# One attention stage, its score banks and the order of its TensorE work regrouped

### Which function is being tuned?

```python
x = L0_attn_x                                  # (8, 1024, 512) float32
xn = layernorm(x)
qkv = einsum('bld,ed->ble', xn, W_qkv).reshape(b, 3, H, L, D_H)     # H = 16 heads of 32
Q, K, V = qkv[:, 0], qkv[:, 1], qkv[:, 2]
scores = einsum('bhqd,bhkd->bhqk', Q, K) * D_H ** -0.5
attn = softmax(scores, axis=-1)
out = einsum('bhqk,bhkd->bhqd', attn, V)       # then transposed to (b, L, 512) and times W_o
x = x + attention(xn) + ffn(xn)                # ffn: two layers of ternary weights with a gelu
```

### What does the change do?

The eight PSUM banks are divided anew: three banks of one head each for the scores, three for the X tiles. Scores, exponents and their semaphores go by one head (64 steps in a group) in place of two heads (32 steps). Scores and X tiles rotate over their three banks; the last of a group goes to bank 1, and `bank_free` gives for each step the earlier step whose reader must be done. TensorE's order in a unit becomes S X S X S, D where there is one, O, X S X. The waits of the other engines are recounted. The number of matmuls, maxima and additions stays, and ScalarE has four exponents of 512 columns in a unit in place of two of 1024.

```diff
@@ -651,6 +651,7 @@
 
 DEN_STEPS = KT_N - POOLED + 1
 X_LATE = 13
+PER_GROUP = 2 * KT_N * HG
 
 
 COLLECT = {5: (1, 1), 13: (0, 0)}
@@ -689,8 +690,8 @@
         nm = sb("negated_maxima", [P, HG * KT_N])
         rows = sb("maxima_rows", [HG * KT_N, 2, P], F16)
         ones = sb("unit_rows", [2, HG * L], F16)
-        psX = ctx.enter_context(nc.psum_tensor("scores_for_maxima", [P, 2, BANK], F32))
-        psS = ctx.enter_context(nc.psum_tensor("scores", [P, 2, 2, BANK], F32))
+        psX = ctx.enter_context(nc.psum_tensor("scores_for_maxima", [P, 3, BANK], F32))
+        psS = ctx.enter_context(nc.psum_tensor("scores", [P, 3, BANK], F32))
         psO = ctx.enter_context(nc.psum_tensor("outputs", [P, BANK], F32))
         psM = ctx.enter_context(nc.psum_tensor("misc", [P, BANK], F32))
         qk_loaded = [[sem(f"qk_loaded{k}{h}") for h in range(HG)] for k in range(2)]
@@ -707,6 +708,21 @@
         ot_stored = [sem("ot_stored0"), sem("ot_stored1")]
         block = ctx.enter_context(nc.Block())
 
+        def bank(k):
+
+            return 1 if k == PER_GROUP - 1 else k % 3
+
+        def bank_free(g, k):
+
+            before = {0: 4, 1: 2, 2: 4, PER_GROUP - 1: 2}.get(k, 3)
+            return lin(g, PER_GROUP, k - before + 1)
+
+        def scored(g, c):
+
+            if isinstance(g, int):
+                return PER_GROUP * g + c
+            return (g[0] * 2) * (g[1] * PER_GROUP // 2) + (g[2] * PER_GROUP + c)
+
         def slot(g, n):
             return g % n if isinstance(g, int) else g[2] % n
 
@@ -753,7 +769,7 @@
         def _(sp):
             def load_qk(n, h):
                 rows_of = flat[batch(n)]
-                wait(sp, s_full, lin(n, 2 * UNITS, -3 * 2 * UNITS))
+                wait(sp, s_full, lin(n, PER_GROUP, -3 * PER_GROUP))
                 for dst, section, begin in ((kT, H * L * wide, 0), (qT, 0, DH)):
                     first = section + (slot(n, 4) * HG + h) * L * wide + begin
                     sp.dma_start_transpose(dst[:, slot(n, 4), h, :],
@@ -833,7 +849,7 @@
             def add(g, hf, j):
                 if j == 1:
                     wait(pool, d_full, lin(g, 2, hf - 1))
-                pool.wait_ge(exp_done, lin(g, 2 * UNITS, 2 * (8 * hf + j) + 2))
+                pool.wait_ge(exp_done, lin(g, PER_GROUP, HG * (8 * hf + j + 1)))
                 if j > 1:
                     pool.wait_ge(added, lin(g, 2 * (POOLED - 1), (POOLED - 1) * hf + j - 1))
                 nc.gpsimd.tensor_tensor(acc[:, hf], pr[:, 0] if j == 1 else acc[:, hf], pr[:, j],
@@ -858,9 +874,9 @@
 
         @block.scalar
         def _(act):
-            def exp(g, w, hp):
-                act.wait_ge(s_full, lin(g, 2 * UNITS, 2 * w + hp + 1))
-                if hp == 0:
+            def exp(g, w, h):
+                act.wait_ge(s_full, lin(g, PER_GROUP, HG * w + h + 1))
+                if h == 0:
 
                     j, q = w % 8, w // 8 - 1
                     wait(act, pv_done, lin(g, UNITS, w - 7))
@@ -868,7 +884,7 @@
                         wait(act, added, lin(g, 2 * (POOLED - 1), (POOLED - 1) * q + max(j, 1)))
                     else:
                         wait(act, d_full, lin(g, 2, q + 1))
-                nc.scalar.activation(pr[:, w % 8, 2 * hp:2 * hp + 2, :], psS[:, hp], ACT.Exp,
+                nc.scalar.activation(pr[:, w % 8, h, :], psS[:, bank(HG * w + h), :], ACT.Exp,
                                      scale=keep["scal"]["escale"]).then_inc(exp_done, 1)
 
             def out_raw(g, hf):
@@ -885,10 +901,10 @@
                 if not exists(g):
                     return
                 for w in units:
-                    exp(g, w, 0)
-                    if due(DEN_OUT, g, w):
-                        denominators(*due(DEN_OUT, g, w))
-                    exp(g, w, 1)
+                    for h in range(HG):
+                        exp(g, w, h)
+                        if h == 0 and due(DEN_OUT, g, w):
+                            denominators(*due(DEN_OUT, g, w))
                     if w == 0 and exists(shift(g, -1)):
                         out_raw(shift(g, -1), 1)
                     if w == 8:
@@ -901,14 +917,14 @@
         @block.vector
         def _(dve):
             def maximum(n, r):
-                dve.wait_ge(x_full, lin(n, per_head * HG, r + 1))
+                dve.wait_ge(x_full, lin(n, PER_GROUP, r + 1))
                 h, t, kh = r // per_head, r % per_head // 2, r % 2
                 if r == 0:
                     wait(dve, nm_ready, lin(n, 1, -1))
-                nc.vector.tensor_reduce(mx[:, slot(n, 2), h, t, kh:kh + 1], psX[:, r % 2, :], axis=AX.X, op=ALU.max).then_inc(max_done, 1)
+                nc.vector.tensor_reduce(mx[:, slot(n, 2), h, t, kh:kh + 1], psX[:, bank(r), :], axis=AX.X, op=ALU.max).then_inc(max_done, 1)
 
             def negate(n):
-                dve.wait_ge(max_done, lin(n, per_head * HG, per_head * HG))
+                dve.wait_ge(max_done, lin(n, PER_GROUP, PER_GROUP))
                 wait(dve, a_full, lin(n, 1))
                 nc.vector.tensor_reduce(nm[:], mx[:, slot(n, 2)].rearrange("p h t k -> p (h t) k"), axis=AX.X, op=ALU.max,
                                         negate=True).then_inc(nm_ready, 1)
@@ -944,22 +960,19 @@
 
         @block.tensor
         def _(pe):
-            def scores(g, w, hp):
+            def scores(g, w, h):
                 hf, i = divmod(w, KT_N)
-                wait(pe, exp_done, lin(g, 2 * UNITS, 2 * w + hp - 1))
-                if w == 0 and hp == 0:
+                wait(pe, exp_done, scored(g, bank_free(0, HG * w + h)))
+                if w == 0 and h == 0:
                     pe.wait_ge(aug_loaded, lin(g, 32, 32))
                     pe.wait_ge(ones_loaded[slot(g, 2)], turn(g, 16) + 16)
-                for k in range(2):
-                    h = 2 * hp + k
-                    last = nc.tensor.matmul(psS[:, hp, k, :], kT[0:AUG, slot(g, 4), h, i:L:KT_N],
-                                            qT[0:AUG, slot(g, 4), h, hf * BANK:(hf + 1) * BANK], start=True, stop=True)
-                last.then_inc(s_full, 1)
+                nc.tensor.matmul(psS[:, bank(HG * w + h), :], kT[0:AUG, slot(g, 4), h, i:L:KT_N],
+                                 qT[0:AUG, slot(g, 4), h, hf * BANK:(hf + 1) * BANK], start=True, stop=True).then_inc(s_full, 1)
 
             def outputs(g, w):
 
                 hf, i = divmod(w, KT_N)
-                pe.wait_ge(exp_done, lin(g, 2 * UNITS, 2 * w + 2))
+                pe.wait_ge(exp_done, lin(g, PER_GROUP, HG * (w + 1)))
                 if w == 0:
                     pe.wait_ge(v_loaded[slot(g, 2)], turn(g, 16) + 16)
                 if i == 0:
@@ -973,8 +986,8 @@
                 h, t, kh = r // per_head, r % per_head // 2, r % 2
                 if r % per_head == 0:
                     pe.wait_ge(qk_loaded[slot(n, 2)][h], turn(n, 32) + 32)
-                wait(pe, max_done, lin(n, per_head * HG, r - 1))
-                nc.tensor.matmul(psX[:, r % 2, :], qT[0:STACK, slot(n, 4), h, t * P:(t + 1) * P],
+                wait(pe, max_done, bank_free(n, r))
+                nc.tensor.matmul(psX[:, bank(r), :], qT[0:STACK, slot(n, 4), h, t * P:(t + 1) * P],
                                  kT[0:STACK, slot(n, 4), h, kh * BANK:(kh + 1) * BANK], start=True, stop=True).then_inc(x_full, 1)
 
             def maxima_rows(g):
@@ -987,7 +1000,7 @@
             def denominators(g, hf, k):
 
                 if k == 0:
-                    pe.wait_ge(exp_done, lin(g, 2 * UNITS, UNITS * (hf + 1)))
+                    pe.wait_ge(exp_done, lin(g, PER_GROUP, HG * KT_N * (hf + 1)))
                     if hf == 0:
                         wait(pe, d_out, lin(g, 2))
                     elif isinstance(g, int) and g == GROUPS - 1:
@@ -1007,22 +1020,21 @@
                 for w in units:
                     x = maxima(g, w)
                     prev = (g, w - 1) if w else (shift(g, -1), UNITS - 1)
-                    if exists(g):
-                        scores(g, w, 0)
-                    if x[0]:
-                        max_scores(*x[0])
-                    if exists(g):
-                        scores(g, w, 1)
-                    if x[1]:
-                        max_scores(*x[1])
+                    for k, h in enumerate((0, 1, 2)):
+                        if exists(g):
+                            scores(g, w, h)
+                        if x[k] and k < 2:
+                            max_scores(*x[k])
                     if due(DEN, g, w):
                         denominators(*due(DEN, g, w))
                     if w == ROWS_AT and exists(shift(g, 1)):
                         maxima_rows(g)
+                    if exists(g) and exists(prev[0]):
+                        outputs(*prev)
                     if x[2]:
                         max_scores(*x[2])
-                    if exists(g) and exists(prev[0]):
-                        outputs(*prev)
+                    if exists(g):
+                        scores(g, w, 3)
```

### What does the profiler show before the change?

One profiled execution on the slowest core, in us unless ns is written; L12 is line 12 of the kernel. 1 busy time (PEld: TensorE's weight loads), 2 busy tenths in 40 slices (PEclk: granted clock), 3 DMA queues, 4 the chain that ended last, 5 costly groups with the idle time before them and its releaser, 6 DMA issues. The chain is left out here.

```text
span 3719.1 us, 54043 instructions
## 1 busy us (share of the span) xinstructions
PE 3449.2 (93%) x17648; PEld 1429.0 (38%) x17648; DVE 2407.9 (65%) x3431; ACT 1838.2 (49%) x1922; POOL 2062.9 (55%) x705
## 2 busy tenths in 40 slices
PE   3999999999999999979999999999999999999587
PEld 2444444444444444423333333333333333332366
DVE  6666666666666666667777777777777777774111
ACT  3444444444444444306666666666666666667211
POOL 0322223333332232208888888888888888889422
PEclk7999999999999999969999999999999999999799
DMA  4122222222222222232223223223223323220365
GB/s 158 69 74 91 74 91 74 91 74 91 70 91 71 86 73 87 68 80 61 68 64 74 68 62 77 67 60 79 65 62 79 65 62 71 68 66 28 128 228 201
DMA packets 376012, 308.26 MB, mean 83 GB/s; under 512 B 300672, under 2 KB 317056, under 8 KB 365440
## 3 DMA queue, kind: packets, MB, share of 16 engines
q1 hardware_dynamic: 375744, 304.69, 29.1%
HBM read 96.99 MB, written 139.46 MB: 64 GB/s over the span
## 5 line engine op out<-in xcount | busy, mean ns | idle before, releaser
L908 DVE TENSOR_REDUCE half_maxima<-scores_for_maxima 128x1 f32<-128x512 f32 x2048 | 1347.0, 687 | 417.9 <-PE scores_for_maxima L977 412.5
L871 ACT ACTIVATE probs<-scores,scalars 128x1024 f32<-128x1024 f32 x1024 | 1092.2, 1112 | 666.3 <-PE scores L955 665.6
L839 POOL TENSOR_TENSOR probs_sum<-probs_sum,probs 128x2048 f32<-128x2048 f32 x256 | 1162.3, 4540 | 16.9
L977 PE MATMUL scores_for_maxima<-k_stackT,q_stackT 96*128 96x512 f16 x2048 | 808.3, 395 | 57.9 <-DMA q_stackT<-stack_scratch 11.2
L955 PE MATMUL scores<-q_stackT,k_stackT 98*128 98x512 f16 x2048 | 615.8, 383 | 21.5 <-issue 17.5
L968 PE MATMUL outputs<-probs,v_rows 128*32 128x512 f32 x4096 | 551.4, 611 | 0.8 <-ACT probs L871 0.8
L977 PEld LDWEIGHTS scores_for_maxima<-k_stackT,q_stackT 96*128 96x128 f16 x2048 | 197.2, 96 | 907.5 <-DVE half_maxima L908 777.1
L839 POOL TENSOR_TENSOR probs_sum<-probs 128x2048 f32<-128x2048 f32 x64 | 290.9, 4545 | 336.5 <-ACT probs L871 336.5
L558 ACT ACTIVATE gelu_out<-psA,scalars 128x1024 f32<-128x1024 f32 x128 | 142.5, 1113 | 668.2 <-PE psA L607 668.2
L607 PE MATMUL psA<-x_hi,ternary_fcT 128*128 128x512 f16 x1024 | 389.4, 380 | 1.4 <-DVE x_lo L431 1.4
L607 PE MATMUL psA<-x_lo,ternary_fcT 128*128 128x512 f16 x1024 | 389.3, 380 | 0.0
(11 more groups left out here) (123 smaller groups left out, 3281.4 us busy)
## 6 DMA issues: line engine op xcount, KB each, us to landing
stack_scratch<-hi_hi_lo_hi_rows SPq DMA_DIRECT2D x32, 1536.0 KB, 5.1
stack_scratch<-hi_hi_lo_hi_rows SPq DMA_DIRECT2D x32, 576.0 KB, 5.9
v_scratch<-v_rows_out SPq DMA_DIRECT2D x32, 576.0 KB, 6.9
x_rows<-in_L_attn_x SPq DMA_DIRECT2D x16, 1024.0 KB, 4.8
x_plus_ffn_scratch<-x_rows SPq DMA_DIRECT2D x16, 1024.0 KB, 3.9
v_rows<-v_scratch SPq DMA_DIRECT2D x32, 512.0 KB, 4.0
inverse_denominators<-denominators_scratch SPq DMA_DIRECT2D x256, 64.0 KB, 2.1
attention_scratch<-out_normed SPq DMA_DIRECT2D x64, 256.0 KB, 2.1
```

The source lines that it names most:

```text
L839: nc.gpsimd.tensor_tensor(acc[:, hf], pr[:, 0] if j == 1 else acc[:, hf], pr[:, j], ALU.add).then_inc(added, 1)
L871: nc.scalar.activation(pr[:, w % 8, 2 * hp:2 * hp + 2, :], psS[:, hp], ACT.Exp, scale=keep["scal"]["escale"]).then_inc(exp_done, 1)
L908: nc.vector.tensor_reduce(mx[:, slot(n, 2), h, t, kh:kh + 1], psX[:, r % 2, :], axis=AX.X, op=ALU.max).then_inc(max_done, 1)
L977: nc.tensor.matmul(psX[:, r % 2, :], qT[0:STACK, slot(n, 4), h, t * P:(t + 1) * P], kT[0:STACK, slot(n, 4), h, kh * BANK:(kh + 1) * BANK], ...
```

### How fast was the old version?

| what | before |
|---|---|
| time, median of 3 | 3723.32 us (3719.41 to 3723.57) |
| profiled execution: time, span | 3720.91 us, 3719.1 us |
| mean granted clock of TensorE | 0.965 |
| TensorE (PE) busy | 3449.2 us, 93% |
| VectorE (DVE) busy | 2407.9 us, 65% |
| GpSimd (POOL) busy | 2062.9 us, 55% |
| ScalarE (ACT) busy | 1838.2 us, 49% |
| 2700 to 3400 us: PE, DVE, ACT, POOL busy | 678.47, 534.36, 451.33, 599.35 us |
| granted clock 1500 to 1900, 1900 to 2700, 2700 to 3400 us | 0.91, 0.99, 1.00 |

### Faster or slower?

The kernel now needs 3.1% less time.

| what | before | after |
|---|---|---|
| time, median | 3723.16 us (3719.41 to 3723.57, 4 runs) | 3604.53 us (3603.33 to 3609.91, 4 runs) |
| profiled execution: time, span | 3720.91, 3719.1 us | 3605.65, 3603.8 us |
| one attention group, first to last `negated_maxima` | 56.04 us | 52.50 us |
| TensorE, VectorE, ScalarE, GpSimd busy | 93, 65, 49, 55% | 93, 65, 55, 58% |

The ratio is 0.9686, 95% interval 0.967 to 0.9703: the changed kernel is 118.6 us faster. The prediction was 3633 us with a range from 3605; the time lies half a microsecond under its low end, and the gain is 119 us where 90 were forecast.

What follows compares the result with a forecast made beforehand. TensorE was taken to bound the attention stage, busy 678 of 700 us. Gains of 2.6, 0.6 and 0.3 us less 0.5 made 3.0 us a group, times 32 groups 96 us, lowered to 90: 3633 us, range 3605 to 3675.

Steps and rivals of the forecast that it cites:

- The hidden wait: TensorE's second of two adjacent X waits 0.29 us for VectorE's maximum; about 9 of 16 units give it back, 2.6 us.
- VectorE just fits: In a unit shortened to about 2.85 us, VectorE's maxima need 2.76 us, from 2.07 us for three.
- three score banks cover the latency: ScalarE's exponents of 512 columns cost near 0.586 us each, 2.4 us a unit, and three score banks cover their latency.
- D beside O: In the 6 units with denominators, one change from X to a float32 matmul goes (0.33 against 0.22 us), giving 0.6 us.
- the few us that had been taken off for the row loads: The maxima's row loads have less time before the next group, so the gain was lowered from 96 to 90 us.
- VectorE past its limit in units 13 to 15: VectorE also negates, splits and inverts there (about 1 us), which pushes it past TensorE and costs 0.5 us.
- The 0.3 us in the unit behind a D burst: The unit following a burst of units with denominators gives 0.3 us more.
- The clock, the way to the other side (3740 us): With TensorE nearly gapless, the attention stage's clock falls to 0.93, the gain is lost, about 3740 us; slower given 0.04.

### Why the prediction found the cause and undersized the gain

A unit of the attention stage is TensorE's work on one tile of keys: four score tiles (S), four tiles of scores for the row maxima (X), the outputs (O), and in 6 of the 16 units of a group a part of the denominators (D). A plain unit has no D and is not the one that also transposes the maxima. The main cause of the 118.6 us is that TensorE no longer waits for VectorE to free one of two banks of X. In 9 of the 16 units the second of two adjacent X tiles started 0.29 us late. Taking the maximum over only half of each tile in the kernel before, with its banks and order unchanged (and the exponents scaled by an eighth), shortened plain units by 0.27 us and gave 94.3 us in all. In the changed kernel three banks and an X after every S but the third, whose X comes behind O, do the same for all 512 columns, and a plain unit falls from 3.14 to 2.85 us. The second cause is that the denominators' matmuls (D) now stand directly ahead of those of the outputs (O), both float32: a unit with D falls by 0.23 us, 44 us in 192 units, and with one float16 X put between them again the changed kernel took 51.8 us more. Against both stands about 0.8 us a group, some 25 us, of new waits where the rotation over three banks begins anew with the next group (the wrap).

**The hidden wait, about 9 units at 0.29 us a group: right.** A busy share of 93% and only 1.4 us of waits listed for TensorE's matmuls in the middle of the stage (1900 to 3400 us) said nothing of it; the distance between starts did. Measured were 0.29 us in 9 units and 0.19 in the one that also transposes the maxima. The weight loads' row on the page before names the releaser, but not the price:

```profile
L977 PEld LDWEIGHTS scores_for_maxima<-k_stackT,q_stackT 96*128 96x128 f16 x2048 | 197.2, 96 | 907.5 <-DVE half_maxima L908 777.1
```

Of these 777.1 us, 468.1 are still listed in the changed kernel, though behind the start of the stage one X a group starts late there, the one at the wrap. Such waits can cost nothing: the load of the X behind O lists 0.84 us in a plain unit, and that X still starts 1.00 us behind O, as it does when it is free.

**VectorE just fits: right in its result, wrong in its number.** I took 0.69 us for each maximum, 2.76 us a unit, from three in 2.07. Those three had waited for their tiles in part. Where they queue, four take 2.49 us, 0.60 from one to the next, so VectorE needs about 2.4 us of a unit of 2.85. Timeline of all engines in the changed kernel:

```profile
2530.50 2.49 DVE L924 TENSOR_REDUCE half_maxima<-scores_for_maxima 128x1 f32<-128x512 f32 x4 [0.25 <-PE scores_for_maxima L990]
...
2530.72 2.43 ACT L887 ACTIVATE probs<-scores,scalars 128x512 f32<-128x512 f32 x4 [0.42 <-PE scores L969]
```

The Trainium skill's page "Perfetto Trace Analysis" (section "Optimizing Scalar/DVE Operations") says that the fixed part of an instruction shows in the profile about twice as long as it keeps the engine busy, since the half that acknowledges the write overlaps with the next instruction. The trace agrees in that the length exceeds the interval: a maximum alone lasts 0.69 us and a queued one adds 0.60; an exponent alone 0.69, and four in a row take 2.43.

**ScalarE: right.** An exponent of 512 columns was put at 0.586 us after a copy of that size. One alone takes 0.689, but four in a row add about 0.58 each, 2.43 us a unit, and ScalarE holds up a plain unit only at the wrap of the banks (below), which the words "three score banks cover the latency" had left out. That holds only in the new order: with the new banks and the old order of TensorE's work (S S X S S X) the fourth S waited for an exponent in each unit and the kernel took 3863.22 us.

**D beside O, one change of kind less at 0.1 us: the term that missed most.** Its cause was right and its size too small. It named the entry into float32 (0.32 us in place of 0.22) and left out the exit: D took 1.00 us ahead of an X and takes 0.88 ahead of O. Six units in a group went from 3.94 to 3.71 us, 0.23 each, which is 1.4 us a group for the 0.6 forecast. Times 32 that is 25 of the 29 us by which the gain was undersized. The other terms were off too, but nearly cancel: about 20 us less than forecast from the unit behind D and the waits at the wrap, about as much more from the transposing unit, the start of the stage, and the few us that had been taken off for the row loads and were not needed.

**VectorE past its limit in units 13 to 15, 0.5 us lost: wrong in its cause, and near in its size by luck.** Units 14 and 15 run at 2.96 and 2.85 us; VectorE, with 2.4 us of maxima in a unit, has room for its other work. What is lost is at the wrap of the banks: 64 steps in a group do not divide by three, so the last step goes to bank 1, and so does step 1 of the next group, two steps later. First the X of that place, timeline of PE in the changed kernel; then the S of the next group, PE and, in the last fence, its weight load:

```profile
2496.35 0.38 PE L969 MATMUL scores<-q_stackT,k_stackT 98*128 98x512 f16 x1
2497.02 0.39 PE L990 MATMUL scores_for_maxima<-k_stackT,q_stackT 96*128 96x512 f16 x1 [0.29 <-DVE half_maxima L924]
```

```profile
2556.90 0.38 PE L990 MATMUL scores_for_maxima<-k_stackT,q_stackT 96*128 96x512 f16 x1
2557.41 0.44 PE L969 MATMUL scores<-q_stackT,k_stackT 98*128 98x512 f16 x1
```

```profile
2557.40 0.14 PEld L969 LDWEIGHTS scores<-q_stackT,k_stackT 98*128 98x128 f16 x1 [0.62 <-ACT probs L887]
```

The X comes 0.67 us behind the S ahead of it and waits for a maximum, the S waits for an exponent and comes 0.51 us behind its X where 0.22 is free: 0.45 and 0.29 us more than a free step. The unit with that X takes 3.28 us and the one with that S 3.19, against 2.85, so 0.8 us a group are lost. These are the trace's own releasers. No kernel with three banks but without the wrap was run, so what it costs in total is not measured.

**The 0.3 us in the unit behind a D burst** was in part the same wait as in the other units. That unit was 3.24 us long in the group that was read for the prediction but 3.15 in most others, so there was no 0.3 us of its own to give. The unit behind the first burst of a group (three units with D in a row) now takes 2.82 us; the one behind the second holds the late X of the wrap and takes 3.28.

**The clock, the way to the other side (3740 us): did not come true.** The granted clock stayed at 0.99 between 1900 and 3300 us, near full 2.4 GHz, with plain units 9% shorter.

Added up for one group: 9 x 0.29 + 0.19 + 6 x 0.23 = 4.2 us given back, 0.43 + 0.34 = 0.8 lost at the wrap, 3.4 net; the groups show 3.54 in the mean. An ordinary group went from 55.09 to 51.65 us, 3.44. The other 0.1 lies in the six groups, every fourth, in which TensorE also pauses for about 3 us for no releaser that the profile shows: one of them happened to be 2 us shorter than the rest in the changed kernel. The 5.5 us ahead of the groups had not been counted in the prediction. They too come from the third bank: at the start of the stage TensorE computes X tiles alone, and from the first X to the first `negated_maxima` it took 46.1 us with two banks, in the old order and in the new one, and 39.7 with three. The steps from X to X there go 0.60 and 0.80 us in turn with two banks, and 0.60 each with three. (The stage itself began 0.9 us later.)

Neither half of the change stands alone. With the new order but two X banks the kernel took 3810.16 us, since maxima not yet done hold the third and fourth X of a unit, 0.46 us together; with the new banks but the old order 3863.22 us. Both are slower than the kernel before. The third X bank had to be paid for by the scores, which went from two pairs of banks to three single ones, and of the two orders that were run with it only S X S X with O ahead of the last S gives an exponent the time that this needs. X on three banks with the scores left in two pairs was not possible beside the other two banks, as it would take nine of eight. On banks, "Perfetto Trace Analysis" of the Trainium skill (section "Optimization Strategy") says that the same gap repeating on the engine that should be saturated can mean too little SBUF or PSUM; here it was 0.29 us in each plain unit, and one bank more removed it.

### What carries over to other kernels?

Look for waits of a pipelined TensorE in the distances between starts, not in its busy share: write down what each step of the repeated unit costs when free and subtract. For the engine that reads a bank, take the interval between queued instructions for its throughput and the length of a lone one for the latency, and check every reuse of a bank, the wrap included, against latency plus the queue ahead. Put float32 matmuls side by side: count both the entry and the exit of each such block.

### What did the runs show of the hardware that was not expected?

- A block of eight 128*32 float32 matmuls takes 0.88 us up to another such block and 1.00 us up to a float16 matmul; a float16 matmul of 512 columns ahead of such a block takes 0.31 to 0.32 us in place of 0.22. Moving one float16 matmul between two blocks cost 0.27 us a unit (51.8 us in 192 units).
- Maxima of 128x512 from PSUM take 0.69 us alone and 0.60 each in a queue; with 256 columns 0.42 alone. Exponents of 128x512 take 0.69 us alone and about 0.58 each in a queue, so two of 512 columns one behind the other last 1.27 us against 1.11 for one of 1024.
- Where TensorE computes X tiles alone, with VectorE reading each, two banks give one tile every 0.70 us in the mean and three give one every 0.60, VectorE's own interval.
